# One load-and-store loop for a pair of runs, other warm-up counts, and group 1's rows finished on VectorE

## The diff under test

SP runs one loop over the 40 tiles of a pair. The warm-ups ahead of run 0 are 12 instead of 18; 14 are new ahead of the ranks of run 3, and those after them are 8 instead of 12. The collects of group 1's last quad lie one gate earlier. Group 1's rows are scaled and added by VectorE instead of GpSimd, and the norm of its quads 2 and 3 is applied by ScalarE instead of VectorE.

```diff
-        VECTOR_NORMED = [..., (("c", 1), 0), (("c", 1), 2), (("c", 1), 3), (("a", 1), 0), (("x", 2), 0)]
+        VECTOR_NORMED = [..., (("c", 1), 0), (("a", 1), 0), (("x", 2), 0)]
...
-            for r in range(RUNS):
-                g = r % GROUPS
-                if g == 0:
-                    start_run(r)
-                    for i in range(RING):
-                        load_tile(r, i)
-                for i in range(TILES + LAG):
-                    if i + RING < TILES:
-                        load_tile(r, i + RING)
-                    elif i < TILES and g < GROUPS - 1:
-                        if i + RING == TILES:
-                            start_run(r + 1)
-                        load_tile(r + 1, i + RING - TILES)
-                    if i >= LAG:
-                        store_tile(r, i - LAG)
+            PAIR = GROUPS * TILES
+            for first in range(0, RUNS, GROUPS):
+                start_run(first)
+                for i in range(RING):
+                    load_tile(first, i)
+                for m in range(PAIR + LAG):
+                    ahead, done = m + RING, m - LAG
+                    if ahead < PAIR:
+                        if ahead == TILES:
+                            start_run(first + 1)
+                        load_tile(first + ahead // TILES, ahead % TILES)
+                    if done >= 0:
+                        store_tile(first + done // TILES, done % TILES)
...  GpSimd
-            add_second_rows(1, 0, 1, 2, 3)
...  ScalarE
             turn_rows(2, 0)
             copy_mixed(0, 3)
-            turn_rows(2, 1)
-            turn_rows(2, 2)
-            turn_rows(2, 3)
+            apply_norm(("c", 1), 2, 3)
+            for k in (1, 2, 3):
+                turn_rows(2, k)
...  TensorE
             ranks(1)
             wait_all_emptied(("ranks", 1))
-            warm_up(18)
+            warm_up(12)
...
             finish_mixer(1)
+            wait_bank(pe, ("ranks", 3))
+            warm_up(14, bank(("ranks", 3)))
             ranks(3)
             wait_all_emptied(("logits", 3))
-            warm_up(12)
+            warm_up(8)
             tiles(GROUPS)
...  VectorE
-            for k in range(3):
-                gate_outputs(0, k)
+            gate_outputs(0, 0)
             collect_pick(1, 3, 0)
+            gate_outputs(0, 1)
+            collect_pick(1, 3, 1)
+            gate_outputs(0, 2)
+            measure(("c", 1), 3)
             gate_outputs(0, 3)
-            collect_pick(1, 3, 1)
-            measure(("c", 1), 3)
             find_norm(("c", 1), LN_EPS_FFN)
             apply_norm(("c", 1), 0)
             measure(("x", 2), 0, 1)
-            apply_norm(("c", 1), 2)
+            scale_rows(("c", 1), 0, 1)
+            add_rows(1, 0, 1)
             measure(("x", 2), 2, 3)
-            apply_norm(("c", 1), 3)
-            for k in range(QUADS):
-                dve.wait_ge(rows_added, k + 1)
-                measure(("a", 1), k)
+            measure(("a", 1), 0, 1)
+            scale_rows(("c", 1), 2, 3)
+            add_rows(1, 2, 3)
+            measure(("a", 1), 2, 3)
```

More of the change, by code:

```diff
@@ L245, in build @@
         bias_added = sem("bias_added")
-        rows_added = sem("rows_added")
         stats_ready = sem("stats_ready")
@@ L325, in token_rows @@
             return ap[g * TOKENS:(g + 1) * TOKENS, :].rearrange("(p j) d -> p j d", p=P)
-        VECTOR_NORMED = [(("c", 0), 0), (("a", 0), 0), (("a", 0), 1), (("c", 1), 0), (("c", 1), 2), (("c", 1), 3), (("a", 1), 0), (("x", 2), 0)]
+        VECTOR_NORMED = [(("c", 0), 0), (("a", 0), 0), (("a", 0), 1), (("c", 1), 0), (("a", 1), 0), (("x", 2), 0)]
         SCALAR_NORMED = [(("x", 0), k) for k in range(QUADS)] + [(("x", 1), k) for k in range(QUADS)]
         SCALAR_NORMED += [(("c", 0), k) for k in (1, 2, 3)] + [(("a", 0), 2), (("a", 0), 3)]
-        SCALAR_NORMED += [(("c", 1), 1)] + [(("a", 1), k) for k in (1, 2, 3)]
+        SCALAR_NORMED += [(("c", 1), k) for k in (1, 2, 3)] + [(("a", 1), k) for k in (1, 2, 3)]
         SCALAR_NORMED += [(("x", 2), k) for k in (1, 2, 3)] + [(("x", 3), k) for k in range(QUADS)]
@@ L587, in ssm_constants @@
                 add(taps[:, CHUNK - 1:CHUNK], taps[:, CHUNK - 1:CHUNK], ssm_in[:, 3 * STATES:]).then_inc(ssm_const, 1)
[L589 to L598, removed]
             ssm_constants()
```

## The program it belongs to

```python
x = L0_attn_x
x = x + 0.5 * ffn(_layernorm(x))       # 8 experts, the best 2 of each token, exact gelu, its own layernorm
x = x + mixer(_layernorm(x))           # depthwise conv, silu, linear scan over 512 steps, gate, projection
x = x + 0.5 * ffn(_layernorm(x))

def ffn(x):
    topk_vals, topk_idx = jax.lax.top_k(x @ Wr.T + br, 2)
    topk_w = jax.nn.softmax(topk_vals, axis=-1)
    for e in range(8):
        cw = jnp.sum(topk_w * (topk_idx == e), axis=-1)
        out = out + cw[:, None] * (gelu(x @ W1[e].T + b1[e]) @ W2[e].T + b2[e])
    return layernorm(out + x) * ln_w + ln_b
```

## The kernel as it stood

| what | before |
|---|---|
| time, three runs | median 491.07 us (488.83 to 491.36) |
| the profiled execution, its time | 489.37 us |
| the profiled execution, its span | 486.7 us |
| mean granted clock of TensorE | 0.843 |
| busy: PE, DVE, ACT, POOL | 356.4, 385.4, 287.1, 294.2 us |
| first tile load of run 0 issued by SP | 65.93 us |
| first expert matmul, run 0 and run 2 | 69.28 and 319.77 us |
| granted clock, 302 to 306 us | 1.00 |
| granted clock, 308 to 320 us | 0.50 |
| granted clock, 320 to 321 and 321 to 322 us | 0.74 and 1.00 |

### One profiled run, no edit

One profiled execution on the slowest core, in us unless ns is written; L12 is line 12 of the kernel. 1 busy time (PEld: TensorE's weight loads), 2 busy tenths in 40 slices (PEclk: granted clock), 3 DMA queues, 4 the chain that ended last, 5 costly groups with the idle time before them and its releaser, 6 DMA issues.

```text
span 486.7 us, 13085 instructions
## 1 busy us (share of the span) xinstructions
PE 356.4 (73%) x4703; PEld 338.9 (70%) x4703; DVE 385.4 (79%) x1087; ACT 287.1 (59%) x387; POOL 294.2 (60%) x299
## 2 busy tenths in 40 slices
PE   8790089999899950699985998499999899920000
PEld 8370088999899950599785998489999899920000
DVE  5998939999988979975798656859876579976876
ACT  4756719888788833342235843758888788805120
POOL 6177778770177757774170577667760477747771
PEclk9565579999999995599977999689999999985555
DMA  8954935565377741211000011155674475522431
GB/s 286 396 150 101 334 99 110 151 146 111 83 159 141 137 106 44 50 48 36 1 1 0 25 55 50 49 115 121 151 150 101 110 142 142 119 80 75 130 74 56
DMA packets 85888, 53.97 MB, mean 111 GB/s; under 512 B 56514, under 2 KB 77250, under 8 KB 85314
## 3 DMA queue, kind: packets, MB, share of 16 engines
q1 hardware_dynamic: 77636, 36.35, 28.1%
q0 software_dynamic: 8192, 16.79, 14.6%
HBM read 16.38 MB, written 26.25 MB: 88 GB/s over the span
## 4 chain that ended last, share of the span: by engine, by line
PE 43%; DVE 26%; issue 10%; POOL 7%; ACT 7%; DMA 5%; DVEq 1%; SPq 0%; ACTq 0%; POOLq 0%
POOL stage L561 6%; PE z_ps L940 4%; PE z_ps L942 4%; PE z_ps L941 4%; PE y_ps L957 4%; PE y_ps L959 4%; PE y_ps L958 4%; DVE st L1186 3%; DVE tile_y L1414 3%; DVE xn L1512 3%; ACT xn L650 2%; DMA slot_y<-tile_y 2%; DVE W L1395 2%; DVE xn L1239 2%; PE z_ps L840 1%
## 5 line engine op out<-in xcount | busy, mean ns | idle before, releaser
L561 POOL DMA_INDIRECT stage<-slot_y,slots x128 | 139.9, 1093 | 89.0 <-issue 88.1
L545 POOL DMA_INDIRECT slot_x<-halves,slots x128 | 136.2, 1064 | 73.0 <-issue 37.2
L705 ACT ACTIVATE hid<-z_ps,scales 128x1024 f32<-128x1024 f32 x80 | 87.2, 1090 | 42.9 <-PE z_ps L942 35.6
L1403 DVE SCALAR_TENSOR_TENSOR split_buf<-hid,scales,split_buf 128x1024 f16<-128x1024 f32 x40 | 51.3, 1283 | 27.9 <-ACT split_buf L709 27.2
L1403 DVE SCALAR_TENSOR_TENSOR turned<-hid,scales,turned 128x1024 f16<-128x1024 f32 (+1 forms) x40 | 49.1, 1229 | 12.9 <-ACT turned L709 8.0
L940 PE MATMUL z_ps<-tile_x,W 128*128 128x128 f16 x320 | 56.0, 220 | 2.5 <-DMA tile_x<-slot_x 2.4
L957 PE MATMUL y_ps<-W,split_buf 128*128 x320 | 55.7, 219 | 2.5 <-DVE split_buf L1403 2.0
L941 PE MATMUL z_ps<-tile_x,W 128*128 128x128 f16 x320 | 55.9, 220 | 0.0
L942 PE MATMUL z_ps<-tile_x,W 128*128 128x128 f16 x320 | 55.8, 220 | 0.0
L959 PE MATMUL y_ps<-W,split_buf 128*128 x320 | 55.7, 219 | 0.0
L958 PE MATMUL y_ps<-W,split_buf 128*128 x320 | 55.7, 219 | 0.0
(11 more groups left out here) (275 smaller groups left out, 1088.5 us busy)
## 6 DMA issues: line engine op xcount, KB each, us to landing
slot_y<-tile_y SPq DMA_DIRECT2D x76, 128.0 KB
slot_x<-tile_y SPq DMA_DIRECT2D x2, 2560.0 KB, 9.6
resid<-in_x SPq DMA_DIRECT2D x8, 256.0 KB, 9.8
stage<-in_W1T SPq DMA_DIRECT2D x1, 2048.0 KB, 14.0
stage<-in_W2T SPq DMA_DIRECT2D x1, 2048.0 KB, 18.2
slot_x<-halves,slots POOLq DMA_INDIRECT x128
stage<-slot_y,slots POOLq DMA_INDIRECT x128, 2.5
vec<-in_vectors SPq DMA_DIRECT2D x1, 1024.0 KB, 10.9
```

The costliest lines, as they stand in the source:

```text
L545: pool.indirect_dma_start(out=slot_x[g], in_=halves[:, g, j, :], in_offset=None, out_offset=bass.IndirectOffsetOnAxis(ap=slots[:, g, k, j: ...
L561: pool.indirect_dma_start(out=stage[:, g, k, j, :], out_offset=None, in_=slot_y[g], in_offset=bass.IndirectOffsetOnAxis(ap=slots[:, g, k, ...
L705: nc.scalar.activation(hid[:, half, :, rows], z_ps[half][:, :, rows], ACT.Gelu, scale=INV1).then_inc(gelu_done, 1)
L1403: nc.vector.scalar_tensor_tensor(hid_lo[tile.slot][:, :, rows], hid[:, half, :, rows], SH, hid_hi[tile.slot][:, :, rows], ALU.mult, ALU.su ...
```

## On the chip

The kernel now needs 1.3% less time.

| what | before | after |
|---|---|---|
| time, 6 runs each on one chip | median 490.67 us (488.83 to 491.87) | median 484.20 us (482.38 to 485.74) |
| ratio after/before | | 0.9871, 95% interval 0.9838 to 0.9904 |
| the profiled execution, its span | 486.7 us | 481.8 us |
| the profiled execution, its time | 489.37 us | 483.83 us |
| mean granted clock of TensorE | 0.843 | 0.846 |

The kernel is faster by 6.3 us by the ratio.

The account below looks back on a forecast made before the run. Bounds: VectorE between gates, PE and ScalarE order at expert phase starts, one tile's load at a change of run. Terms -1.7 - 1.0 - 0.2 + 0.2 = -2.7 us gave 488.4 us, range 485.4 to 491.4.

Parts of the forecast that it names:

- all three terms: Change of run by the SP loop -1.7 us, warm-ups of the second expert phase -1.0 us, mixer +0.2 us.
- Of the 2.5 us that TensorE waits for that tile, 1.7 were counted: Change of run: both waits for the fifth tile should go, neighbouring VectorE waits may take some back; -1.7 us.
- Eight warm-ups for twelve: Second expert phase: first tile's matmuls start 1.8 us earlier but all run at the half clock; -1.0 us.
- the fourteen new warm-ups: Ahead of run 3's ranks: fit into 7.06 us idle, take about 3 us, then the clock falls again.
- the way to a larger gain: Start of the second expert phase: the fourteen warm-ups hold the clock up for the start; about 486 us.
- Twelve warm-ups for eighteen at the very start: First expert phase: first tile's load lands close to the warm-ups' end, so six fewer give only -0.2 us.
- The mixer part comes out 0.2 us slower: Mixer: earlier norm, longer wait for ScalarE and exchanged VectorE work leave the measures' end at about 255 us; +0.2 us.
- the wait for ScalarE's copies: Mixer: norm comes about 1.6 us forward, but the next measure waits longer for ScalarE's copy, already 0.43 us.
- the eight operations: Mixer: VectorE gains eight scale and add operations, 5.6 us, and loses two norm applications, 3.61 and 1.95 us.
- a danger: Expert phase starts: fewer warm-ups and later ScalarE row copies may raise the clock 3 us later; 493.0 us.

Follow-up runs that it names:

- run 3: No follow-up run: a stretch of tiles inside every kernel version, the second run of the second pair; it has no measured kernel time of its own.

## Afterwards

### Why the prediction was wrong

The direction was right and every place of gain but the mixer was named, yet 2.7 us were forecast and 6.3 us measured (5.2 us in a repeat on another chip). The main cause of the gain, about half of it, is the single load-and-store loop. Put alone into the kernel before, it took 3.2 us off; with the old loop put back into the changed kernel, that kernel took 487.16 instead of 484.73 us. SP works its list in order. In the old order the load of a pair's 25th tile stood behind the last two stores of the first run, which wait for VectorE, so 7.6 us passed between two loads where 2.5 us do now. The rest comes from the start of the second pair (2.4 us in the traces) and from group 1's mixer (1.4 us). What made the forecast miss its range is that all three terms were set too low, by 1.1, 1.4 and 1.6 us.

- **Of the 2.5 us that TensorE waits for that tile, 1.7 were counted.** Mis-sized. The rest was held back for waits on VectorE, without a row for it, and none was due: in the pair of traces the two changes of run gained 0.95 + 1.83 = 2.8 us, and the tiles behind them run in step. The old loop also costs more in some executions: in four traces with it the two changes of run took 2.2, 2.8, 3.2 and 4.0 us more than the steady step. In the last of these, the kernel with only the mixer part changed, the clock fell to 1.2 GHz behind the first wait, which cost 1.4 us more over the next tiles. The prediction had the clock in mind for the starts of the phases only.
- **Eight warm-ups for twelve start the first tile of the later pair 1.8 us earlier, but all at the half clock, so 1.0 us were counted, and nothing for the fourteen new warm-ups.** The clock was the step that failed, in two places. The first tile began at the half clock before as well, so the 0.8 us taken off were too much: with the shorter warm-up and a first tile at 1.2 GHz its matmuls started 1.7 us earlier and 1.4 us were kept, in both traces of that kind. And the fourteen were worth something: from run 3's norm to the first gelu the changed kernel took 11.58 us, not 13.94, and 12.51 us without the fourteen, so about 0.9 of the 2.4 us are theirs (one trace without them; with the warm-ups of before, this stretch varied by 0.7 us between traces with the moment at which the clock rose). The prediction had the fourteen run in 3 us at the full clock and the clock fall behind them. With these warm-ups alone in the kernel before, exactly that was seen (3.37 us, then 3.87 us idle, 12.24 us in all). In the five traces that also have the mixer part the clock never fell in the gap behind them. In four it had fallen ahead of them or while they ran; they took 5.0 to 5.8 us, the clock rose again, and 0.6 to 2.3 us were left idle. In the fifth they took 3.37 us and the clock stayed up through 3.86 us of idle time. All five took 11.58 to 11.83 us, and in four of them the first tile then waited for its load (0.55 to 1.68 us), so more warm-ups could not have brought more there. That the fourteen hold the clock up for the start had been named as the way to a larger gain; it was the likelier case. The Trainium skill, "TensorE: Matmul & The Clock Gate", section "Wait — 56ns, not 53.3ns?", gives 106.7 ns from start to start for 128 columns at 1.2 GHz and 55.6 ns at 2.4 GHz; the trace has 0.107 and 0.056 us.
- **Twelve warm-ups for eighteen at the very start give 0.2 us.** Not told from nothing: 484.73 us with twelve, 485.25 us with eighteen on one chip. The first tile's start is set by its load, which GpSimd's scatter releases; TensorE waits for it for 1.84 and 1.01 us there. In the first trace after, the gap of 2.80 us came with a fall of the clock; from load to gelu it took 5.68 us there, 4.77 us with eighteen.
- **The mixer part comes out 0.2 us slower.** Wrong in sign. That the wait for ScalarE's copies would grow was right (0.43 to 2.30 us). But the eight operations took 5.18 us, not 5.6, against 5.56 us for the two norm applications that VectorE lost, and the norm behind them ended 0.6 us earlier against the gates: 23.17 to 23.19 us in all seven traces with this part, 23.79 to 23.81 us in the three without. The larger share lay outside VectorE: group 1's transposes and first gate products ran at 2.4 GHz from about 262 us on, not 266, which brought another 0.8 us. In the six other traces of the part it was 1.3 us. Over all ten traces this stretch, from the norm to group 1's first gate, is the shorter the sooner the clock rises behind the norm: 29.73 to 29.75 us where it rose within 1.4 us, 30.20 us at 3.3 us (the first trace after), 30.29 us at 4.8 us and 31.01 us at 7.2 us. The last two values are of kernels without the part, so the clock can rise earlier without it too, and 0.7 us of this share need not belong to the change. The prediction used the later router products and warm-ups only as a danger; that they stand closer to the transposes and shorten the idle time ahead of them, from 5.05 to 0.27 us, it did not count. In the times, the part alone is not told from no change (0.7 us less, interval from 2.2 less to 0.8 more), so its 1.4 us are shown by traces only.

The sum of the traces: 2.8 + 2.4 + 1.4 = 6.6 us, less the 1.5 us lost at the start in that trace, leaves 5.1 us; the two spans differ by 4.9 us. The parts alone gave 3.2 + 1.3 + 0.7 = 5.2 us in the times, the last two not told from 0. What lies between 5.2 and 6.3 us is within the intervals.

### What to carry to other kernels

Where one in-order queue issues both loads and stores, look at the ends of its loops: a loop of its own for each run drains the stores ahead of the next run's loads; one loop over both runs, with the same distance between load and store, took 3.2 us of 490 off here and cost nothing elsewhere in its trace. Where a trace shows a wait of an engine that is busy on both sides of it, and no row shows another wait growing in its place, count it whole, and add what a longer one does to TensorE's clock. Warm-ups are surest where they fill an idle time nearly to its end: with 0.6 to 2.3 us left the clock held in four traces of four, with 3.9 us left in one of two. Their number matters little while the stage behind them waits for a transfer.

### What the runs showed of the hardware

- VectorE's normalising of four 128x128 f32 steps took 3.61 us while GpSimd worked on its scale and add operations, and 1.11 us without; the 2.50 us more are near the two GpSimd operations (1.26 and 1.27 us) that started in that stretch. The Trainium skill, "GPSIMD Engine Reference", section "1. Specifications", states that GpSimd shares its SBUF interfaces with VectorE, with contention for VectorE instructions in a 2-port mode or with two SBUF inputs. The trace agrees in that VectorE is slowed beside GpSimd; it does not show the mode.
- The same code did not reach the first tile load at the same time: it was issued between 64.53 and 68.57 us in ten traces. GpSimd's 32 indirect DMAs of the first scatter take about 0.96 us each, but in the trace before one of them, in the trace after two, and in the traces of the loop alone and of the run 2 warm-ups alone three took 2.02 us; the trace with the earliest load has none. The last part, from the last gelu to the end, varied from 61.2 to 63.1 us. So a difference of 1 to 2 us between two spans says nothing until it is found at a place that the change touches; the distances between neighbouring gelus, which repeat to 0.2 us away from the changes of run, do.
- The clock fell and rose at other places relative to the program from run to run: ahead of run 0, with eighteen or twelve warm-ups, it rose between 66.8 and 69.1 us. A gap of 2.80 us behind them was followed by a fall at 70.7 us while one of 1.84 us was not, and the same 3.87 us of idle time ahead of run 3's ranks saw the clock fall in one trace and not in another (3.86 us).
